# Tokens copied out to memory during the attention groups, their buffer used as three more weight slots; another order and shared evictions at the end

**Trace summary.** How to read it: one execution, slowest core, us unless ns; L and a number is a source line. 1 busy time by engine, 2 the same in 40 slices (tenths; PEclk the granted TensorE clock), 3 DMA queues, 4 the chain that set the end, 5 groups by cost and what they waited for, 6 DMA issues and landing times.

```text
span 483.7 us, 9272 instructions
## 1 busy us (share of the span) xinstructions
PE 419.8 (87%) x3570; PEld 297.5 (62%) x3570; DVE 237.0 (49%) x485; ACT 159.0 (33%) x470; POOL 152.9 (32%) x320
## 2 busy tenths in 40 slices
PE   6998897998799599999999978899978768777895
PEld 3546564867486399999999964455534434334552
DVE  0187997799983638777776650112111111111353
ACT  1076102054012525766666672221211111102122
POOL 0047775777750326445454340000000000000042
PEclk9999998899999679999999985999998989989955
DMA  8972043720023699000020050799999999999134
GB/s 266 370 237 67 1 164 131 266 99 3 2 100 91 225 427 410 9 3 1 1 100 1 1 196 1 295 407 422 423 421 421 422 423 421 421 423 422 76 110 121
DMA packets 27231, 101.58 MB, mean 210 GB/s; under 512 B 4527, under 2 KB 15793, under 8 KB 18353
## 3 DMA queue, kind: packets, MB, share of 16 engines
q1 hardware_dynamic: 25457, 100.81, 53.6%
q0 software_dynamic: 1728, 0.16, 0.7%
HBM read 92.25 MB, written 8.70 MB: 209 GB/s over the span
## 4 chain that ended last, share of the span: by engine, by line
PE 61%; DVE 13%; DMA 13%; ACT 5%; SPq 3%; issue 3%; POOL 0%; POOLq 0%; DVEq 0%; ACTq 0%
DMA arena<-weights 13%; DVE arena L752 8%; PE psum L515 5%; PE psum L630 5%; PE psum L437 5%; PE psum L525 5%; PE psum L653 4%; PE psum L419 4%; PE psum L609 4%; PE psum L445 4%; PE psum L407 3%; SPq L386 3%; DVE psum L749 3%; PE psum L696 3%; PE psum L564 3%
## 5 line engine op out<-in xcount | busy, mean ns | idle before, releaser
L419 PE MATMUL psum<-arena 128*128 128x128 f32 x540 | 64.9, 281 | 13.5 <-DVE arena L752 9.9
L419 PEld LDWEIGHTS psum<-arena 128*128 128x128 f32 x540 | 62.1, 151 | 18.6 <-DVE arena L752 12.0
L752 DVE TENSOR_TENSOR arena<-arena,psum 128x2304 f32<-128x2304 f32 x27 | 68.9, 2553 | 7.5 <-PE psum L419 6.7
L1265 POOL TENSOR_TENSOR arena<-arena 113x192 f32<-113x192 f32 x16 | 9.4, 590 | 181.5 <-ACT arena L1066 181.5
L883 DVE COPY arena<-psum 128x192 f32<-128x192 f32 x16 | 5.7, 358 | 121.5 <-PE psum L653 121.5
L609 PE MATMUL psum<-arena 128*32 128x384 f32 (+1 forms) x384 | 37.9, 464 | 21.2 <-issue 19.5
L1054 ACT ACTIVATE arena<-psum 128x768 f32<-128x768 f32 x16 | 13.0, 811 | 122.3 <-PE psum L630 122.3
L630 PE MATMUL psum<-arena 128*32 128x384 f32 x512 | 52.7, 530 | 0.0
L653 PE MATMUL psum<-arena 128*32 128x192 f32 x768 | 35.6, 327 | 4.1 <-DMA arena<-weights 4.1
L630 PEld LDWEIGHTS psum<-arena 128*32 128x32 f32 x512 | 19.7, 117 | 26.3 <-issue 26.3
L653 PEld LDWEIGHTS psum<-arena 128*32 128x32 f32 x768 | 27.0, 110 | 10.9 <-issue 6.2
(11 more groups left out here) (156 smaller groups left out, 742.8 us busy)
## 6 DMA issues: line engine op xcount, KB each, us to landing
arena<-weights SPq DMA_DIRECT2D x64, 1152.0 KB, 24.9
far_d<-arena SPq DMA_DIRECT2D x3, 1152.0 KB, 8.6
arena<-far_d SPq DMA_DIRECT2D x3, 1152.0 KB, 5.4
arena<-x_halo SPq DMA_DIRECT2D x2, 1296.0 KB, 11.4
arena<-x_cols SPq DMA_DIRECT2D x2, 1152.0 KB, 7.7
off_d<-arena SPq DMA_DIRECT2D x3, 768.0 KB, 4.5
out<-arena SPq DMA_DIRECT2D x3, 672.0 KB, 4.2
arena<-txt SPq DMA_DIRECT2D x1, 1848.0 KB
```

Of the source, the lines that this page charges most:

```text
L419: last = nc.tensor.matmul(acc[:, 128 * n:128 * n + 128], piece(c, wt, slice(128 * half, 128 * half + 128)), ident, is_transpose=True, star ...
L752: nc.vector.tensor_tensor(pixels(prod_v[:, n % PRODS]), window(ck, i, j), bcast_c(tap_w), ALU.mult).then_inc(prod_v_done, 1)
```

**Timings so far.**

- median of 3 runs: 486.94 us (485.88 to 489.27)
- profiled execution: 485.76 us, its span 483.7 us
- mean granted clock of the PE: 0.927
- PE busy: 419.8 us (87%)
- DVE, ACT, POOL busy: 237.0, 159.0, 152.9 us
- DMA moved: 101.58 MB, mean 210 GB/s
- chain that ended last: PE 61%, DVE 13%, DMA 13%, ACT 5%

**Task.**

```python
h = jnp.concatenate([h, txt], axis=1)                      # (32, 113, 192)
h = h + attn(layernorm(h), W_qkv, b_qkv)                   # retention mask, no softmax
h = h + ffn(layernorm(h), ...)

# ffn: x is (32, 113, 192), fc1_weight (64, 192, 768), fc2_weight (64, 768, 192), all float32
xn = rms_norm(x, norm_weight)
logits = einsum('sd,btd->bst', l2_normalize(slots) * scale[:, None], l2_normalize(xn))
dispatch_w, combine_w = softmax(logits, axis=-1), softmax(logits, axis=-2)
y = einsum('btd,bst->bsd', xn, dispatch_w)
y = gelu(einsum('sio,bsi->bso', fc1_weight, y) + fc1_bias)
y = einsum('sio,bsi->bso', fc2_weight, y) + fc2_bias
out = einsum('bsd,bst->btd', y, combine_w)
```

**Modification.**

- The ring has 16 slots. Three of them (numbers 10, 12 and 15) lie over h, which is padded from 6144 to 6912 columns. Before such a slot is first loaded, its images of h are copied to a tensor in memory, as soon as their groups have passed the last stage that reads h. These three slots are retired after their last chunk, and h is brought back in three pieces behind the last chunk's load.
- The activations' turned buffer g1T is doubled; the last group is turned before the last but one group's "down", and the order of the last transposes changes.
- Small matmuls on the identity whose result is unused (`keep_going`) are put between the last transposes.
- In the combination two pairs are gathered ahead, three PSUM pairs instead of two hold the combined results, and ACT copies the odd pairs' rows where DVE copied all.
- The stores are cut in nine pieces instead of five, beside the last row's.

```diff
--- before.py
+++ after.py
@@ -53,7 +53,8 @@
 PIECES = len(SAMP_CUT) - 1
 CONSTS = 7
-STORE_CUT = (0, 4, 8, 12, 14, 16)
+STORE_CUT = (0, 2, 4, 6, 8, 10, 12, 14, 15, 16)
+DEEP = 3
 HB = B // 2
@@ -65,11 +66,15 @@
 CW = 3 * FF
 CHUNKS = 4 * MG
-RING, RING_MAIN = 13, 10
+RING, RING_MAIN = 16, 10
+PATCH_SLOT, TEMP_SLOTS, H_SLOTS = 11, (13, 14), (10, 12, 15)
+SPILL_CUT = (0, 12, 24, B)
+RELOAD_CUT = (0, 4, 10, HB)
+RETIRE_FROM = CHUNKS - RING - 6
 
 
 def fusion_program(nc, x_halo, x_cols, x_quads, w_off, b_off, w_conv, bn_g, bn_b, txt, wq_t, wk_t, b_q, w_v, b_v,
-                   slots, scale, weights, fc1_b, fc2_b, norm_w, ident_in, decay_in, grid_in, base_in, off_d, far_d, out):
+                   slots, scale, weights, fc1_b, fc2_b, norm_w, ident_in, decay_in, grid_in, base_in, off_d, far_d, h_d, out):
     f32, i32, u32 = mybir.dt.float32, mybir.dt.int32, mybir.dt.uint32
...
@@ -159,11 +166,15 @@
 
         region(KEEP, KEEP + SHARED)
+        h_at = place["at"]
         h = carve(TOK, B, D)
+        carve(128, len(H_SLOTS) * CW - B * D)
 
         patch_at = place["at"]
         patch_tok = carve(DC, 2, PT * PT, B)
-        ring_at = [place["at"] + CW * r for r in range(RING_MAIN)] + [patch_at]
+        ring_at = {r: place["at"] + CW * r for r in range(RING_MAIN)}
+        ring_at[PATCH_SLOT] = patch_at
+        ring_at.update({r: h_at + CW * n for n, r in enumerate(H_SLOTS)})
         carve(128, RING_MAIN, CW)
@@ -172,9 +183,9 @@
         vt = carve(TOK, 3, 2, D)
         pt = carve(TOK, 2, 2, TOK)
-        ring_at += [temps_at + CW * r for r in range((place["at"] - temps_at) // CW)]
-        assert len(ring_at) == RING
-        ring = [arena[:, at:at + CW] for at in ring_at]
+        assert place["at"] - temps_at >= len(TEMP_SLOTS) * CW
+        ring_at.update({r: temps_at + CW * n for n, r in enumerate(TEMP_SLOTS)})
+        ring = [arena[:, ring_at[r]:ring_at[r] + CW] for r in range(RING)]
         up_w = [r.rearrange("p (t n) -> p t n", n=FF) for r in ring]
@@ -198,9 +209,10 @@
         yT = carve(DC, 2, HB, 2, SLOTS)
         g1 = carve(128, 1, FF)
-        g1T = carve(128, 1, FT, 128)
+        g1T = [carve(128, FT, 128), arena[:, turned_at:turned_at + FF].rearrange("p (j n) -> p j n", n=128)]
         y2 = carve(128, 2, D)
-        pair_y = carve(2 * SLOTS, 4, D)
+        pair_y = g1.rearrange("p a (r d) -> p (a r) d", d=D)
+        out_part = g1T[0][0:TOK].rearrange("p j n -> p (j n)").rearrange("p (r d) -> p r d", d=D)
 
@@ -232,7 +244,8 @@
         pair_ps = [bank(n)[:, 0:D] for n in (2, 3)]
 
-        fin_ps = [(bank(6)[0:TOK, 0:D], bank(0)[0:TOK, 0:D]), (bank(7)[0:TOK, 0:D], bank(1)[0:TOK, 0:D])]
+        fin_ps = [[bank(n)[0:TOK, 0:D] for n in pair] for pair in ((6, 0), (7, 1), (4, 5))]
+        warm_ps = bank(0)[:, 0:128]
 
...
@@ -294,6 +309,16 @@
         chunk_of = {user: n for n, user in enumerate(order_of_chunks())}
         user_of = {n: user for user, n in chunk_of.items()}
+
+        slot_of, loads_of, freed_by, loads = {}, {}, {}, [0] * RING
+        free_slots = [(r, None) for r in range(RING)]
+        for n in range(CHUNKS):
+            slot, freed_by[n] = free_slots.pop(0)
+            loads[slot] += 1
+            slot_of[n], loads_of[n] = slot, loads[slot]
+            if slot not in H_SLOTS or n < RETIRE_FROM:
+                free_slots.append((slot, n))
+        last_in_h = max(n for n in range(CHUNKS) if slot_of[n] in H_SLOTS)
 
@@ -374,15 +399,27 @@
 
 
+            def wait_used(n):
+                kind, pair = user_of[n]
+                sp.wait_ge(fc1_done if kind == "up" else fc2_done, pair // 2 + 1)
+
+            def spill(n):
+
+                lo, hi = SPILL_CUT[n], SPILL_CUT[n + 1]
+                sp.wait_ge(s["z_done"], hi // 2)
+                sp.dma_start(h_d[:, D * lo:D * hi], h[:, lo:hi, :].rearrange("p b d -> p (b d)")).then_inc(spilled, 16)
+                sp.wait_ge(spilled, 16 * (n + 1))
+
             def load_chunk(n):
-                r = n % RING
-                if n == RING_MAIN:
+                r = slot_of[n]
+                if n == PATCH_SLOT:
                     sp.wait_ge(s["tokT_done"], NG)
-                if n == RING_MAIN + 1:
+                if n == TEMP_SLOTS[0]:
                     sp.wait_ge(s["attn_done"], NG)
-                if n >= RING:
-                    kind, pair = user_of[n - RING]
-                    sp.wait_ge(fc1_done if kind == "up" else fc2_done, pair // 2 + 1)
+                if n < RING and n in H_SLOTS:
+                    spill(H_SLOTS.index(n))
+                if freed_by[n] is not None:
+                    wait_used(freed_by[n])
                 sp.dma_start(ring[r], weights[n]).then_inc(ld_ring[r], 16)
@@ -390,6 +427,9 @@
             for n in range(CHUNKS):
                 load_chunk(n)
+            wait_used(last_in_h)
+            for n, (lo, hi) in enumerate(zip(RELOAD_CUT[:-1], RELOAD_CUT[1:])):
+                sp.dma_start(h[:, 2 * lo:2 * hi, :].rearrange("p b d -> p (b d)"), h_d[:, 2 * D * lo:2 * D * hi]).then_inc(ld_h[n], 16)
             for lo, hi in zip(STORE_CUT[:-1], STORE_CUT[1:]):
@@ -611,7 +651,7 @@
             def wait_chunk(kind, pair):
                 n = chunk_of[kind, pair]
-                pe.wait_ge(ld_ring[n % RING], 16 * (n // RING + 1))
+                pe.wait_ge(ld_ring[slot_of[n]], 16 * loads_of[n])
 
@@ -625,7 +665,7 @@
                         for i in range(MS):
                             n = MS * q + i
-                            w = up_w[chunk_of["up", n // 2] % RING]
+                            w = up_w[slot_of[chunk_of["up", n // 2]]]
                             tile = 1 if j else 2 * (i % 2)
@@ -649,8 +689,8 @@
                     for j in range(FT):
                         for i in slots:
-                            w = down_w[chunk_of["down", 2 * q + i // 2] % RING]
-                            last = nc.tensor.matmul(y2_ps[32 * i:32 * i + 32, :], g1T[:, 0, j, 32 * i:32 * i + 32], w[:, i % 2, j, :],
+                            w = down_w[slot_of[chunk_of["down", 2 * q + i // 2]]]
+                            last = nc.tensor.matmul(y2_ps[32 * i:32 * i + 32, :], g1T[q % 2][:, j, 32 * i:32 * i + 32], w[:, i % 2, j, :],
                                                     start=False, stop=(j == FT - 1), tile_position=(0, 32 * i), skip_group_check=True)
@@ -665,42 +705,52 @@
             pe.wait_ge(ld_bias, 32)
             pe.wait_ge(y_cleared, 1)
-            for q in range(MG + 1):
+            def keep_going(n):
+                for _ in range(n):
+                    nc.tensor.matmul(warm_ps, ident, ident, start=True, stop=True)
+
+            for q in range(MG):
                 if q:
                     turn(q - 1)
-                if q < MG:
-                    up(q)
+                up(q)
                 if q >= 2:
                     turn_back(q - 2)
+                if q == MG - 1:
+                    turn(q)
                 if q:
                     down(q - 1)
+            turn_back(MG - 2)
+            down(MG - 1)
+            keep_going(3)
             turn_back(MG - 1)
-
+            keep_going(4)
             pe.wait_ge(yT_taken, MG)
 
             def gather_pair(p):
 
                 if p >= 2:
-                    pe.wait_ge(pair_taken, p - 1)
+                    pe.wait_ge(pair_taken[p % 2], p // 2)
                 for j in range(2):
                     last = nc.tensor.transpose(pair_ps[p % 2][:, DC * j:DC * j + DC], yT[:, j, p].rearrange("p b s -> p (b s)"), ident[0:DC, 0:DC])
                 last.then_inc(pair_done, 1)
 
             def combine(p):
-                pe.wait_ge(pair_taken, p + 1)
-                if p >= 2:
-                    pe.wait_ge(out_done, p - 1)
-                    pe.wait_ge(out_scaled, p - 1)
+                pe.wait_ge(pair_taken[p % 2], p // 2 + 1)
+                if p >= DEEP:
+                    pe.wait_ge(out_done, p - DEEP + 1)
+                    pe.wait_ge(out_scaled, p - DEEP + 1)
                 for b in range(2):
                     rows = slice(SLOTS * b, SLOTS * b + SLOTS)
-                    last = nc.tensor.matmul(fin_ps[p % 2][b], combT[rows, p, :], pair_y[rows, p % 4, :], start=True, stop=True)
+                    last = nc.tensor.matmul(fin_ps[p % DEEP][b], combT[rows, p, :], pair_y[rows, p % 4, :], start=True, stop=True)
                 last.then_inc(fin_done, 1)
 
             gather_pair(0)
+            gather_pair(1)
+            keep_going(2)
             for p in range(HB):
-                if p + 1 < HB:
-                    gather_pair(p + 1)
                 combine(p)
+                if p + 2 < HB:
+                    gather_pair(p + 2)
 
@@ -868,24 +918,37 @@
             def add_first(p):
                 ve.wait_ge(fin_done, p + 1)
-                nc.vector.scalar_tensor_tensor(h[:, 2 * p, :], fin_ps[p % 2][0], rsum2[:, 2 * p:2 * p + 1], h[:, 2 * p, :], ALU.mult, ALU.add).then_inc(out_done, 1)
-
-            for q in range(MG):
+                if p in RELOAD_CUT:
```

(59 more changed lines are left out.)

**Estimate beforehand.** Transfers were taken to set the pace from 404 to 446 us, the PE the combination. 486.9 - 8.4 - 1.0 - 8.6 + 0.4 - 0.3 = 469.0, plus 1.8 for denser stores and copy back: 470.8 us, range 467 to 480.

**Outcome.**

| | before | after |
|---|---|---|
| median | 486.75 us (485.88 to 489.27, 4 runs) | 599.66 us (599.11 to 600.00, 4 runs) |
| ratio, 95% interval | | 1.23 (1.2267 to 1.2334) |
| span of the profiled execution | 483.7 us | 597.4 us |
| mean granted clock | 0.927 | 0.855 |
| busy PE, DVE, ACT, POOL | 419.8, 237.0, 159.0, 152.9 us | 427.4, 234.0, 161.5, 152.6 us |

The account below looks back on a forecast made before the run.

Parts of the forecast that it names:

- The copy out falls into idle time, the copy back takes about 7 us.: DMA nearly idle from 200 to 280 us takes the copy out; copy back behind the last chunk, about 7 us, just in time.
- The way to slower: Late copy back delays additions and stores, each by 7 us, and the clock falls: 492 us; slower given 0.02.
- Three slots bring 3 x 2.80 = 8.4 us.: Weight stream: three more chunks move into idle DMA time, 2.80 us each, so the last chunks land 8.4 us sooner.
- Turning the last group ahead gains 1.0 us.: Before the last long weight wait: turn and eviction leave the chain, a small eviction and transpose enter; about 1.0 us gained.
- If the clock holds, 16 pairs save 8.6 us.: Combination: 0.89 us a pair at full clock instead of 0.51 + 0.92, saving 8.6 us; holding given 6 in 10.
- the prediction's terms for clock, turn and store: At the end: combination at full clock 8.6 us, turn ahead 1.0, smaller last store 0.3, added matmuls costing 0.4.
- The added matmuls hold the clock.: Before the combination: added matmuls fill the short PE waits after which the clock fell at 457 to 458 us; cost 0.4 us.

**Why the kernel became slower, and where the prediction went wrong.**

**The main cause.** Each copy of the tokens to memory and back is one transfer over 113 partitions. 113 is prime, and such a transfer ran on one of the 16 DMA engines: 27 GB/s at a DMA share of 0.06 to 0.07, where the weights have 422 GB/s. With the same copies cut into 112 rows and one row the kernel took 474.5 instead of 599.7 us. With only the copies back cut so it took 516.4 us: the copies out cost 42 us, because 49 chunks were asked for only after the last of them (at 343.3 us; with 112 + 1 rows the weights flow again from about 304 us), and the copies back 83 us, because the additions waited for each piece (39 us for 12 images). The Trainium skill states the rule ("DMA: Bandwidth & Descriptors", section "Why a DMA increments its semaphore by 16 and not by 1"): a copy runs on the largest number of engines up to 16 that divides the slowest dimension of both sides. The traces agree for 113 and for 17 rows (shares 0.06 to 0.07) and for 112 (share 0.78 and more), and, if each engine closes its share with one small packet, so do 22 = 13 + 9 such packets for 104 + 9 rows and 23 = 15 + 8 for 105 + 8.

**"The copy out falls into idle time, the copy back takes about 7 us."** This step failed. It took 2.8 MB by the weight stream's 422 GB/s, measured on transfers of 128 partitions. The copies out took 40, 44 and 36 us from issue to the next issue, and the queue that waited for them held back the weights; the copies back took 27, 39 and 39 us. Even cut into 112 rows and one, and issued behind the last chunk, the copies back needed 13.4 us, not 7, but nothing waited for them there. There was a hint in the code: the kernel before stores its output as 112 rows and the last row by itself. The way to slower was named (a late copy back delays the additions), but with 7 us, from the same bandwidth, and held for 2 in 100.

**"Three slots bring 3 x 2.80 = 8.4 us."** Too large even with the copies cut into 112 rows and one: the kernel with both parts took 474.5 us and that with 13 slots and only the new end 479.3 us, 4.8 us. Three things took the rest. By the landings in the traces the last chunk was complete at 452.4 us with 13 slots, and at 445.6 us with 16 slots and the copies back issued only after it: 6.8 us sooner; why not 8.4 is not shown. Issued right behind the last chunk, the copies back shared the engines with it: 440 to 452 us ran at 223 GB/s at a share of 1.03, and it landed at 448.7 us. And once the weights come earlier, the PE is next: issued later, the copies back left a kernel of 473.3 us, in which the PE has a chain of its own from the last "up" on (up, GELU, turn, down, turn back). That "up" began 6.8 us earlier than with 13 slots (434.59 against 441.38), and took 5.8 instead of 4.1 us, with the granted clock at 0.72 from 438 to 440 us; "down" ended 5.4 us earlier.

**"Turning the last group ahead gains 1.0 us."** Not seen. The last "down" waited for the last chunk with or without it, and ended at 454.4 us before and at 454.6 us with only the new end; the combination began at 456.8 and 457.4 us. The prediction followed the chain from the wait that ended at 446.41 us and passed over this later one, of about 1 us, inside the last "down".

**"If the clock holds, 16 pairs save 8.6 us."** Right in mechanism and in size, hidden in the changed kernel: there the PE sat idle for 15 us and more before each piece of h and ran the combination at 0.50. In the traced kernels whose copies back were cut, or that had none, the clock was at 1.00 in the combination and a pair took 0.32 + 0.51 = 0.83 us instead of 1.43; with only the new end the 16 pairs took 12.1 us where they had taken 20.4. The new end alone brought 479.3 us against 488.2, 8.9 us; the prediction's terms for clock, turn and store make 8.6 + 1.0 + 0.3 - 0.4 = 9.5 us, but by the profiled executions nearly all of the 8.9 is the clock. And the clock is not the new end's alone: one execution of the kernel before took 478.5 us at a mean clock of 0.946, as the kernels whose clock held (0.942 to 0.954), while its other 19 timed beside the experiments had 0.920 to 0.928. That execution has no trace; if its clock held in the combination, the new end beside the clock is worth nothing that these times show (477.1 to 481.0 us).

**"The added matmuls hold the clock."** Not borne out as the cause: without them the traced run held 1.00 too, and three of four runs took 474.3 to 476.2 us; the fourth took 485.6 us at a mean clock of 0.926. Which of the other changes at the end (two pairs gathered ahead, shared copies, turn ahead) makes the clock hold in most runs was not tried one by one.

**The sum.** 470.8 us was forecast; with the one transfer shape repaired the kernel takes 474.5, and 473.3 with the copy back issued later. The forecast was wrong for the kernel as written by 129 us, 125 of them through a bandwidth taken from transfers of another shape.

**What to carry to other kernels.**

Before a transfer is put down at the stream's bandwidth, look at its number of rows: 113 and 17, both prime, left it on one engine of 16, and 16 times slower than the weight stream, while 105 = 7 x 15 did not. Cut off the remainder (padding to 128 rows was not tried here). When a wait is shortened by prefetching, take the gain only as far as the next chain allows, and check what new transfer stands in the queues behind the last one that matters. A transfer that is put into "idle time" still has a price when something else waits for its completion.

**What the runs showed of the hardware.**

- A transfer of 113 rows of 9216 bytes moved at 27 GB/s, out and back; one of 17 rows at 24 to 28 GB/s. One of 112 rows moved out at 260 GB/s.
- A transfer closed with 16 packets under 512 B for 128 rows, 1 for 113, 13 + 9 for 104 + 9 and 15 + 8 for 105 + 8. These are the engines of the divisor rule, if each closes its share with one.
- The copies back of 112 rows together with the last chunks moved 223 GB/s at a DMA share of 1.03, and 290 to 310 GB/s at 1.01 to 1.07 without weights beside them, where 128-row chunks have 413 to 422 GB/s at about 1.0: a full share is not full bandwidth. Why 112 rows are slower per byte was not tried.
- The combination ran at a granted clock of 1.00 for 12 us with the PE busy throughout (0.83 us a pair), and at 0.50 for 15 us before, also busy throughout: in these traces the same work stayed at the level at which it was. With only the copies back cut, the clock fell to 0.50 at the end of the experts and was back at 1.00 before the combination.
